# Expert weights on the gelu's output in a mixture-of-experts layer, and one PSUM bank per chunk

### What is the reference?

```python
x = x + xattn(layernorm(x), ctx)                     # 8 x 128 tokens, 128 channels
rn = layernorm2(layernorm(x)) * gamma + beta
probs = softmax(rn @ gate_w.T)                       # 8 experts
comb = weights of the two largest, 0 for the others  # n x e
h = gelu(einsum('nc,efc->enf', layernorm(x), w1))    # F = 256
y = einsum('enf,ecf->enc', h, w2)
out = x + einsum('enc,ne->nc', y, comb)
```

### What does the change do?

The expert's weights now multiply h_sb between the gelu and the rounded copy (weigh_h), for all units but the first two; those two keep the weighing of the second products. The remaining second products of a chunk add up in one PSUM bank, which ScalarE copies out (y_out). h_sb gets a third buffer, POOL's additions go, and ScalarE issues high(k - 1) after gelu(k). On VectorE low(k - 1) stands after weigh_h(k).

```diff
 UNITS = E * CH
 PARTS = 3
 
+DIRECT = 2
+
 
 def build(nc, x, ctxT, pack_k, pack_v, row, w1T, w2T, comb_d, out):
     with ExitStack() as ctx:
...
         q_part = sb("q_part", [P, 3, B * S], BF16)
         rest = sb("rest", [P, 4, HALF * S])
 
-        h_sb = [rest[:, FH * u:FH * (u + 1), :] for u in range(2)]
+        h_sb = [rest[:, FH * u:FH * (u + 1), :] for u in range(2)] + [sb("h_sb2", [P, FH, N])[:, :, :]]
         h_hi = [sb(f"h_hi{v}", [P, FH, N], F32R) for v in range(PARTS)]
         h_lo = [sb(f"h_lo{v}", [P, FH, N], F32R) for v in range(PARTS)]
         pk = sb("pk", [P, 3 * D + 4 + E])
...
         f1_done, gelu_done, hhi_done, hlo_done, f2_done, yw_done, yT_done, y_done, acc_done, filled_y = (
             sem(n) for n in ("f1_done", "gelu_done", "hhi_done", "hlo_done", "f2_done", "yw_done", "yT_done",
                              "y_done", "acc_done", "filled_y"))
+        wt_done = sem("wt_done")
         out_done = sem("out_done")
 
         block = ctx.enter_context(nc.Block())
...
                                     bo_sb.rearrange("p (o d) -> p o d", o=1).broadcast_to([P, B, D]),
                                     ALU.add).then_inc(xb_done, 1)
 
-            nc.gpsimd.memset(y_T[:, :, :], 0.0).then_inc(filled_y, 1)
 
             def split(hi, lo, raw, n, done):
...
             x_lo(B - 2)
             x_lo(B - 1)
 
-            def add_up(k):
-
-                u, ch = k % 2, k // E
-                pool.wait_ge(yw_done, k + 1)
-                after(pool, yT_done, k)
-                nc.gpsimd.tensor_tensor(y_T[:, ch, :], y_w[u][:, :], y_T[:, ch, :], ALU.add).then_inc(yT_done, 1)
-            pool.wait_ge(filled_y, 1)
-            for k in range(UNITS - 2):
-                add_up(k)
-
 
         @block.scalar
         def _(act):
...
             def gelu(k):
                 u = k % 2
                 act.wait_ge(f1_done, k + 1)
-                after(act, hlo_done, k - 1)
-                nc.scalar.activation(h_sb[u][:, :, :], ps[:, 2 * u:2 * u + 2, :], ACT.Gelu).then_inc(gelu_done, 1)
+                after(act, hlo_done, k - 2)
+                nc.scalar.activation(h_sb[k % PARTS], ps[:, 2 * u:2 * u + 2, :], ACT.Gelu).then_inc(gelu_done, 1)
 
             def high(k):
 
-                act.wait_ge(gelu_done, k + 1)
+                if k < DIRECT:
+                    act.wait_ge(gelu_done, k + 1)
+                else:
+                    act.wait_ge(wt_done, k + 1 - DIRECT)
                 after(act, f2_done, k + 1 - PARTS)
-                nc.scalar.activation(h_hi[k % PARTS][:, :, :], h_sb[k % 2][:, :, :], ACT.Copy).then_inc(hhi_done, 1)
+                nc.scalar.activation(h_hi[k % PARTS][:, :, :], h_sb[k % PARTS], ACT.Copy).then_inc(hhi_done, 1)
+
+            def y_out(ch, halves=(0, 1)):
+                act.wait_ge(f2_done, E * (ch + 1))
+                for h in halves:
+                    a = slice(2 * S * h, 2 * S * h + 2 * S)
+                    nc.scalar.activation(y_T[:, ch, a], ps[:, 4 + ch, a], ACT.Copy).then_inc(yT_done, 1)
 
             for k in range(UNITS):
                 gelu(k)
-                high(k)
+                if k >= 1:
+                    high(k - 1)
+                if k == E + 1:
+                    y_out(0)
                 if k < 3:
                     x_T(B - 3 + k)
                 if k == 4:
                     exp_gate(1)
                     nc.scalar.activation(warm[:, :], consts[:, 0, 0:1], ACT.Gelu).then_inc(warm_done, 1)
+            high(UNITS - 1)
+            y_out(1)
 
 
         @block.vector
...
                 u, v = k % 2, k % PARTS
                 dve.wait_ge(hhi_done, k + 1)
                 after(dve, f2_done, k + 1 - PARTS)
-                nc.vector.tensor_tensor(h_lo[v][:, :, :], h_sb[u][:, :, :], h_hi[v][:, :, :], ALU.subtract)\
+                nc.vector.tensor_tensor(h_lo[v][:, :, :], h_sb[v], h_hi[v][:, :, :], ALU.subtract)\
                     .then_inc(hlo_done, 1)
 
             def weigh(k):
                 u, e = k % 2, k % E
                 dve.wait_ge(cb_in[k // 2], 16)
                 dve.wait_ge(f2_done, k + 1)
-                after(dve, yT_done, k - 1)
                 nc.vector.tensor_tensor(y_w[u][:, :], ps[:, 4 + u, :], cb[k // E][:, e, :], ALU.mult).then_inc(yw_done, 1)
+
+            def weigh_h(k):
+
+                dve.wait_ge(cb_in[k // 2], 16)
+                dve.wait_ge(gelu_done, k + 1)
+                nc.vector.tensor_tensor(h_sb[k % PARTS], h_sb[k % PARTS],
+                                        cb[k // E][:, k % E:k % E + 1, :].broadcast_to([P, FH, N]), ALU.mult)\
+                    .then_inc(wt_done, 1)
 
             def add_out(ch):
...
             low(1)
             residual(B - 1)
             stats_x1(B - 1)
+            third_norm(B - 1)
+            weigh_h(2)
+            weigh(0)
             low(2)
-            third_norm(B - 1)
-            weigh(0)
+            weigh(1)
             for k in range(3, UNITS):
-                if k == UNITS - 2:
-                    low(k)
-                weigh(k - 2)
+                weigh_h(k)
+                if k == 5:
+                    gate_weights(1, 0)
+                if k == 6:
+                    gate_weights(1, 2)
+                if k >= 4:
+                    low(k - 1)
                 if k == 4:
                     gate_logits(1)
                 if k == 5:
                     gate_weights(1, 1)
-                if k != UNITS - 2:
-                    low(k)
-                if k == 4:
-                    gate_weights(1, 0)
-                if k == 5:
-                    gate_weights(1, 2)
-                if k == 6:
+                if k == 7:
                     comb_out_copy(1)
-                if k == 11:
+                if k == 12:
                     add_out(0)
-            weigh(UNITS - 2)
-            weigh(UNITS - 1)
+            low(UNITS - 1)
             add_out(1)
...
                 if k < 2:
 
                     pe.wait_ge(x1_done, B - 1 + k)
-                after(pe, yw_done, k - 1)
+
+                own = k < DIRECT
+                if k == DIRECT:
+                    pe.wait_ge(yw_done, 1)
+                if k == E:
+                    pe.wait_ge(yw_done, 2)
+                bank = 4 + (k if own else ch)
+                first_e, last_e = own or k in (DIRECT, E), own or e == E - 1
                 for fh in range(FH):
                     for i, (l, r) in enumerate(((w2_hi, h_hi), (w2_lo, h_hi), (w2_hi, h_lo))):
-                        last = nc.tensor.matmul(ps[:, 4 + u, :], l[:, e, fh, :], r[v][:, fh, :],
-                                                start=(fh == 0 and i == 0), stop=(fh == FH - 1 and i == 2))
+                        last = nc.tensor.matmul(ps[:, bank, :], l[:, e, fh, :], r[v][:, fh, :],
+                                                start=(first_e and fh == 0 and i == 0),
+                                                stop=(last_e and fh == FH - 1 and i == 2))
                 last.then_inc(f2_done, 1)
 
             def out_turn(ch, y, start, stop):
...
                     turn_x(B - 1)
                 if k == 2:
                     gate_products(1)
-                if k == 5:
+                if k == 6:
                     comb_turn(1)
                 if k + 3 < UNITS - 1:
                     first(k + 3)
                 if k == E + 1:
-                    pe.wait_ge(yT_done, E)
-                    out_turn(0, y_T[:, 0, :], True, True)
-            pe.wait_ge(yT_done, UNITS - 2)
+                    for u in range(DIRECT):
+                        pe.wait_ge(yw_done, u + 1)
+                        out_turn(0, y_w[u], u == 0, False)
+                if k == E + 2:
+                    pe.wait_ge(yT_done, 2)
+                    out_turn(0, y_T[:, 0, :], False, True)
             pe.wait_ge(acc_done, 2)
-            out_turn(1, y_T[:, 1, :], True, False)
-            pe.wait_ge(yw_done, UNITS - 1)
-            out_turn(1, y_w[0], False, False)
-            pe.wait_ge(yw_done, UNITS)
-            out_turn(1, y_w[1], False, True)
+            pe.wait_ge(yT_done, 4)
+            out_turn(1, y_T[:, 1, :], True, True)
 
 
 # ---- launch: inputs in the layouts the program reads ----
```

### What does the profiler show before the change?

How to read it: one execution, slowest core, us unless ns; L and a number is a source line. 1 busy time by engine, 2 the same in 40 slices (tenths; PEclk the granted TensorE clock), 3 DMA queues, 4 the chain that set the end, 5 groups by cost and what they waited for, 6 DMA issues and landing times.

```text
span 130.5 us, 2848 instructions
## 1 busy us (share of the span) xinstructions
PE 100.3 (77%) x1076; PEld 74.6 (57%) x1076; DVE 100.0 (77%) x176; ACT 68.8 (53%) x97; POOL 80.1 (61%) x116
## 2 busy tenths in 40 slices
PE   0067985133696889889969999699779999999790
PEld 0014652012575667557756787488558888887590
DVE  5499399988738999999657785769999976755822
ACT  4013425020634546756576867499976677579000
POOL 6490799999940065466980563994429988582900
PEclk9999999755569999999995999999999999999999
DMA  3998699823400000000000039600001970200002
GB/s 118 202 320 259 183 217 303 187 79 94 125 5 10 3 5 3 8 0 10 8 0 0 0 84 318 250 1 0 3 0 30 318 300 5 80 0 0 0 0 80
DMA packets 9468, 11.77 MB, mean 90 GB/s; under 512 B 1040, under 2 KB 8016, under 8 KB 9456
## 3 DMA queue, kind: packets, MB, share of 16 engines
q1 hardware_dynamic: 9216, 10.95, 28.4%
q0 software_dynamic: 240, 0.66, 2.0%
HBM read 7.84 MB, written 0.56 MB: 64 GB/s over the span
## 4 chain that ended last, share of the span: by engine, by line
PE 60%; DVE 23%; issue 5%; DMA 5%; ACT 3%; POOL 1%; DVEq 0%; ACTq 0%
PE ps L869 18%; PE ps L885 18%; DVE mx L541 10%; PE ps L819 9%; PE ps L778 3%; PE ps L893 3%; DVE xn L497 3%; DMA q_res<-q_part 3%; PE ps L790 3%; DMA x_all<-in_x 2%; DVE nm L547 2%; DVE rden L555 2%; PE ps L732 2%; ACT prob L413 2%; PE ps L844 1%
## 5 line engine op out<-in xcount | busy, mean ns | idle before, releaser
L377 POOL TENSOR_TENSOR y_T<-y_w,y_T 128x512 f32<-128x512 f32 x14 | 27.2, 1940 | 12.2 <-DVE y_w L686 11.4
L678 DVE TENSOR_TENSOR h_lo<-rest,h_hi 128x1024 fp32r<-128x1024 f32 x16 | 21.8, 1361 | 5.1 <-ACT h_hi L470 5.0
L541 DVE TENSOR_REDUCE mx<-ps 128x8 f32<-128x1024 f32 x16 | 19.4, 1217 | 4.3 <-PE ps L778 4.3
L413 ACT ACTIVATE prob<-ps 128x1024 f32<-128x1024 f32 x16 | 16.3, 1018 | 9.3 <-PE ps L790 9.3
L464 ACT ACTIVATE rest<-ps 128x1024 f32<-128x1024 f32 x16 | 16.4, 1023 | 7.7 <-PE ps L869 7.0
L470 ACT ACTIVATE h_hi<-rest 128x1024 fp32r<-128x1024 f32 x16 | 17.0, 1061 | 0.5
L272 POOL TENSOR_TENSOR rs<-mv,consts 128x1 f32<-128x1 f32 (+1 forms) x10 | 2.8, 284 | 20.1 <-DVE mv L573 17.9
L885 PE MATMUL ps<-h_hi,w_hi 128*128 128x512 f32 x32 | 12.9, 404 | 2.4 <-issue 2.4
L869 PE MATMUL ps<-xf_hi,w_lo 128*128 128x512 f32 x32 | 13.7, 427 | 0.0
L869 PE MATMUL ps<-xf_hi,w_hi 128*128 128x512 f32 x32 | 13.1, 410 | 0.0
L869 PE MATMUL ps<-xf_lo,w_hi 128*128 128x512 f32 x32 | 13.1, 409 | 0.0
(11 more groups left out here) (108 smaller groups left out, 206.0 us busy)
## 6 DMA issues: line engine op xcount, KB each, us to landing
k_res<-comb_T_dram SPq DMA_DIRECT2D x4, 512.0 KB, 6.2
q_res<-comb_T_dram SPq DMA_DIRECT2D x4, 512.0 KB, 5.9
q_res<-q_part SPq DMA_DIRECT2D x10, 128.0 KB, 2.5
k_res<-k_part SPq DMA_DIRECT2D x9, 128.0 KB, 2.8
w_raw<-in_w1T SPq DMA_DIRECT2D x1, 1024.0 KB, 9.0
w_raw<-in_w2T SPq DMA_DIRECT2D x1, 1024.0 KB, 9.2
x_all<-in_x SPq DMA_DIRECT2D x2, 256.0 KB, 4.3
ctx_T<-in_ctxT SPq DMA_DIRECT2D x2, 256.0 KB, 5.5
```

Of the source, the lines that this page charges most:

```text
L377: nc.gpsimd.tensor_tensor(y_T[:, ch, :], y_w[u][:, :], y_T[:, ch, :], ALU.add).then_inc(yT_done, 1)
L413: nc.scalar.activation(prob[h][:, :, :, :], ps_t, ACT.Exp, scale=float(DK) ** -0.5)\
L541: nc.vector.tensor_reduce(mx[b % 2][:, :, h:G:2], banks, AX_X, ALU.max).then_inc(max_done, 1)
L678: nc.vector.tensor_tensor(h_lo[v][:, :, :], h_sb[u][:, :, :], h_hi[v][:, :, :], ALU.subtract)\
```

### How long did it take before?

| what | before |
|---|---|
| median of three runs | 132.01 us (131.96 to 132.46) |
| profiled execution, its span | 132.31 us, 130.5 us |
| TensorE busy | 100.3 us (77%) |
| VectorE busy | 100.0 us (77%) |
| ScalarE busy | 68.8 us (53%) |
| POOL busy | 80.1 us (61%) |
| L377, POOL's y_T additions, 14 | 27.2 us, 1940 ns each |
| L686, VectorE's weighing, 8 of 16 | 5.5 us, 689 ns each |
| weights from DRAM, issue to landing | 6.2 us (chunk 0), 5.9 us (chunk 1) |

### What was predicted before the run?

TensorE was taken to set the expert stage's pace, 2.80 us per unit; +7 start, +6 gate, +6 weights, +4 last eight units and 0.7 shorter end made some +22 us: 154 us, range 145 to 161.

### Faster or slower?

Run time went up by 17.2%.

The changed kernel takes 155.34 us (median of four runs, 155.03 to 158.04) against 132.24 us before (131.96 to 133.46); the ratio is 1.172, 95% interval 1.165 to 1.179. It is slower by about 23 us. Medians and ranges here are of all runs, but each ratio is of the fast runs alone, as some executions of a kernel are one to three per cent longer. The profiled execution took 155.03 us, its span is 152.8 us against 130.5 us.

A forecast was written before the change was run, and what follows sets the result against it.

The forecast's parts named there:

- The main cause: Expert stage, first to second products: gelu, weighing multiplication, copy and subtraction in in-order queues take 3.7 us against TensorE's 2.80 us.
- What bounds the kernel, and what the change removes: Expert stage: TensorE sets the pace at 2.80 us per unit; POOL's additions and fourteen of sixteen weighings are off its chain.
- The start: First units: copies stand behind gelus waiting for x_T; a serial run of 5.9 us for two units, +7 us at second(2).
- The gate of the second chunk: Gate of chunk 1, in the same VectorE queue: the existing wait of 1.58 us there grows, +6 us.
- The weights of the second chunk: Chunk 1's weights: wanted before high, not after second, while their turn comes later; some 6 us, estimated +6 exposed.
- The last eight units: Last eight units: two units take 6.5 us, about 3.3 a unit, against 2.80 us of TensorE products; about +4 us.
- The end: End of the kernel: it gets 0.7 us shorter.
- The way to the other side: Expert stage: with slack queues, VectorE's 2.5 us a unit fits under 2.80, TensorE's waits vanish, about 129 us; faster 0.05.

### Why was the prediction right, and where its sum was wrong?

The forecast was slower by about 22 us, to 154 us; measured were 155.3 us. The direction and the main cause held. Of the five terms of the sum two were close, two were off by 1.2 and 1.4 us, one had the wrong mechanism for most of its time, and one thing, the clock, was not in it. That the total came so close is partly luck: for +7, +6, +6, +4 and -0.7 us the parts of the expert stage gave 7.1, 4.6, 7.2, 6.3 and -0.8 us, 24.3 us in all against 22.3 forecast, and an attention that ended 2.0 us earlier in this execution, which was no part of the forecast, brought the spans back to 22.3 us apart.

**The main cause.** An expert's way from its first to its second products (gelu, weighing, copy, subtraction) became longer than the products that TensorE has to do meanwhile, for two reasons: the weighing now stands in that way, and each engine works through its own order, which puts a unit's copy and subtraction behind the next unit's gelu and weighing. TensorE's idle time ahead of the second products went from 2.4 to 18.0 us. Either reason makes more than half of the loss by itself. ScalarE's new order alone, put into the old kernel with the old weighing and POOL's additions, took 146.96 against 133.57 us. The changed kernel with the old order of ScalarE and VectorE, the rest of the change kept, took 152.74 against 132.52 us: ScalarE, which then has the next gelu queued behind its wait for the weighing, waited 29.1 us for it in 14 units. Put together they cost less than their sum. Within this, the second chunk's weights are wanted before the copy instead of after the second products: with that wait taken away (the second chunk multiplied by the first chunk's weights, its own left out of the output) the changed kernel took 147.98 us, 7.4 us less.

**What bounds the kernel, and what the change removes.** It was said that TensorE sets the pace in the expert stage and that POOL's additions and the old weighing are not on its chain. That held: POOL's busy time fell by 29 us, VectorE's rose by 2 us, and no gain shows anywhere in the stage but 0.8 us at its end.

**The start, forecast +7 us.** The step was that the first copies stand behind a gelu which waits for the attention's last transposes, which wait for the second products, which wait for the copies. Measured from the end of attention to the third unit's second products: +7.1 us, with waits of ScalarE of 3.14 and 4.50 us at those transposes. The two rounds took 5.70 and 6.56 us where 5.9 was reckoned; 1.25 us of the second round are six matmuls at half clock. Moving the first two copies back to their own gelu gave 5.8 us of it back.

**The gate of the second chunk, forecast +6 us.** The step was that the gate's operations lie in the same VectorE queue, so that TensorE's old wait of 1.58 us there grows; its size was given without a working. It cost 4.6 us, 1.4 us less, and the mechanism held. ScalarE has the gate's exponential and two loads of function tables (1.28 us each) ahead of the sixth unit's gelu. They were done at 96.21 us, 0.1 us before that unit's first products, and the gelu started at 96.33 us. VectorE, whose order puts the sixth unit's weighing ahead of the fifth unit's subtraction and of the rest of the gate, stood idle for 3.05 us until that gelu was done, and worked on almost without a gap from 97.49 to 105.05 us, two weighings of 1.22 us among it. TensorE waited 1.21 and 1.50 us for its subtractions. ScalarE's new order alone, in the old kernel, cost 3.8 us there.

**The weights of the second chunk, estimated +6 us exposed.** The step was that they are wanted earlier, before the copy, while their turn comes later. It cost 7.2 us up to the eighth second products, with one wait of TensorE of 7.03 us: the write to DRAM 1.40 us, the spread 4.14 us, and the weighing and subtraction of 1.22 us each behind them. The estimate was 1.2 us short. The late turn is part of it: the weights were computed at 103.93 us, but in TensorE's order their turn stands behind the seventh unit's second products and ran at 109.48 us, 5.5 us later, where before it followed within 0.8 us. No run moved the turn.

**The last eight units, forecast +4 us from a loop of 3.3 us a unit.** This is the step that failed. The rate was right where the loop sets the pace: 3.35 us a unit over two units with the second chunk's weights at hand, 3.31 us over three with ScalarE's new order alone in the old kernel. But it counted in few units. The part grew by 6.3 us, but TensorE's waits in it only from 0.77 to 2.0 us (0.53, 0.88 and 0.63 us), since the first chunk's output turn and the early first products of the last unit gave TensorE other work while it would have waited. What filled the part instead: two turns of 0.89 us each that moved here from the end, and about 2.7 us of matmuls at half clock behind the wait for the weights (2.90 and 2.57 us for six matmuls that take 1.40). With 1.3 us of added waits these make 5.7 of the 6.3 us.

**The clock, not in the sum.** The forecast priced every product at 1.40 us. Five groups of six matmuls on the chain took 2.65, 2.44, 2.77, 2.90 and 2.57 us, 6.3 us more in all. It lies inside the terms above, and not all of it lengthened the time: the 2.44 and 2.77 us stand at the gate, and with three edits in (the first two copies back at their own gelu, the first products one unit further ahead, no wait for the second chunk's weights) the granted clock was 1.00 from 85 to 106 us and the part with the gate still took 15.28 us against 15.61. There the half clock seems to have filled time in which TensorE would have waited. Right behind the wait of 7.03 us the granted clock is 0.50, as stretches of the changed kernel show (bounds and length in us, then busy us and count of TensorE, its weight loads, VectorE, ScalarE and POOL, then the granted clock, the DMA share and GB/s):

```profile
110.00:115.00 5.00, 1.15 (x5) 0.57 (x4) 0.07 (x1) 1.27 (x2) 0.00 (x0) 0.90 0.32 129
115.00:120.00 5.00, 1.82 (x4) 1.49 (x5) 4.33 (x4) 1.06 (x1) 0.00 (x0) 0.50 0.72 294
120.00:125.00 5.00, 5.00 (x15) 3.88 (x14) 0.50 (x2) 1.98 (x4) 0.00 (x0) 0.57 0.00 0
125.00:130.00 5.00, 4.47 (x20) 3.34 (x19) 4.23 (x4) 2.62 (x3) 0.00 (x0) 1.00 0.01 3
```

TensorE was nearly idle in the first stretch, and was given 1.2 GHz instead of 2.4 when it came back. The Trainium skill, in "TensorE: Matmul & The Clock Gate", section "What's actually happening", says that the throttled level is the default and that activity releases it; this trace agrees, as in the third stretch TensorE is busy throughout and the fourth has the full clock. With the wait taken away the granted clock stayed 1.00 there, and the last eight units took 2.4 us less.

**The end, forecast 0.7 us shorter.** Behind the last unit's second products it is 0.8 us shorter: one output turn instead of three, less ScalarE's copy out of PSUM.

**The way to the other side.** A fall to 129 us was given for the case that the queues have slack. VectorE's 2.4 us a unit does fit under 2.80 us, and with the first products issued one unit further ahead the second products of two pairs of units lay 2.81 us apart without a wait. So in the last eight units VectorE's load was not what cost the time; what was missing was lead. At the gate it counted: there VectorE was busy for 4.86 of 5.00 us from 100 to 105 us, and the chain ran through it. The edit took the time to 151.59 us only, as the start, the gate and the wait for the weights stayed.

What stays open: which of the steps left in the queues make the last 10.0 us that remain with three edits in (the first two copies back at their own gelu, the first products one unit further ahead, no wait for the second chunk's weights; 142.98 us). They were located, 4.3 us at the start, 4.2 us at the gate and 1.5 us behind it, but not taken apart further. How much an earlier turn of the second chunk's weights would give back was not measured either.

### What carries over to other kernels?

When an operation is put between two stages of a pipeline, add up the way through every in-order queue from the first stage to the second, the next unit's work that stands ahead included, and compare it with the work that the pacing engine has in hand meanwhile. Here 3.7 us stood against 2.8 us although no engine was full over the span, and busy shares said nothing about it. Putting the queues back into their old order does not rescue the change when the added operation itself makes the way too long: the changed kernel with both old orders was still 13.7% slower than the one before. Look above all where two such queues wait for each other at the start, and where data that used to be wanted late is now wanted early: those two places cost 7 us each.

### What did the runs show of the hardware that was not expected?

VectorE's subtraction of two SBUF operands (128x1024) took 1.22 or 1.23 us in every unit of the changed kernel, where POOL has no additions. In the kernel before its mean was 1.36 us, and one that started at 88.42 us, while POOL's additions ran until 89.62 us, took 2.27 us. The Trainium skill, in "SBUF — State Buffer", section "SBUF: two separate sides", says that such an operation of VectorE and one of POOL that reads SBUF block each other for the whole instruction; this case agrees, as 2.27 us is about the 1.2 us to the end of the addition and most of its own length. Whether it cost time before is open: that subtraction and a gate operation of 1.52 us, whose like took 0.42 us, stood in VectorE's queue ahead of the subtraction for which TensorE waited 1.58 us, and no run took the additions away alone.

The clock also fell after short waits in a row: in the changed kernel TensorE waited 1.96 us before second(0) and 2.32 us before second(1) with products between, and six matmuls of second(1) took 2.65 us instead of 1.40. With ScalarE's new order alone, in the old kernel, the same waits were 1.96 and 2.31 us and the six matmuls took 2.55 us.
